# Two attentions of a decoder: where the softmax divides, and which operand of the context product moves

**Profiler page.** The page is one execution under the profiler, slowest core; times in us unless marked ns, Lnnn a source line. Parts: engine busy times, 40 slices in busy tenths (PEclk is TensorE's granted clock), DMA queues, the critical chain, the costliest instruction groups (busy, mean ns, idle before and its releaser), DMA issues. The chain is left out here.

```text
span 807.9 us, 16514 instructions; the slowest of 8 cores (794.4 to 807.9 us)
## 1 busy us (share of the span) xinstructions
PE 694.8 (86%) x6804; PEld 529.9 (66%) x6804; DVE 440.9 (55%) x941; ACT 325.8 (40%) x725; POOL 186.2 (23%) x189
## 2 busy tenths in 40 slices
PE   1969988888879898898888579999999997788998
PEld 1748777777858677777687355566656894445665
DVE  0659776886859677742234576666565144232111
ACT  1853552146332363222232366666566114432222
POOL 1004004410343004422114123333233002221111
PEclk9989999899998899896789799999999996857999
DMA  6050020202011021614200730000000494000700
GB/s 190 14 211 1 3 107 1 107 3 106 1 64 45 3 81 51 195 34 135 93 2 1 268 85 1 1 2 1 1 2 1 130 346 173 1 0 1 278 15 7
DMA packets 11162, 55.71 MB, mean 69 GB/s; under 512 B 2576, under 2 KB 4240, under 8 KB 6864
## 3 DMA queue, kind: packets, MB, share of 16 engines
q1 hardware_dynamic: 10944, 54.39, 19.7%
q10 hardware_dynamic: 144, 0.26, 0.1%
HBM read 54.46 MB, written 0.13 MB: 68 GB/s over the span
## 5 line engine op out<-in xcount | busy, mean ns | idle before, releaser
L1163 DVE SCALAR_TENSOR_TENSOR dn_ct<-dn_raw,dn_cw,dn_ct 128x256 f32<-128x256 f32 x192 | 88.5, 527 | 1.9 <-ACT dn_ct L988 1.7
L1642 POOL TENSOR_SCALAR mla_prob<-mla_prob,mla_rec 128x1601 f32<-128x1601 f32 x32 | 51.4, 1605 | 119.7 <-DVE mla_rec L1714 119.7
L709 PE MATMUL bank<-xnT,dn_w 128*128 128x256 f32 x256 | 68.0, 421 | 1.8 <-issue 1.0
L1690 DVE TENSOR_REDUCE mla_nh<-bank 128x1 f32<-128x800 f32 x64 | 60.5, 986 | 10.6 <-PE bank L1572 10.3
L709 PEld LDWEIGHTS bank<-xnT,dn_w 128*128 128x128 f32 x256 | 52.2, 211 | 11.1 <-issue 1.4
L1572 PE MATMUL bank<-mla_rot,mla_q 64*128 64x400 f32 (+1 forms) x256 | 54.8, 536 | 2.8 <-DVE mla_q L1560 1.6
L977 ACT ACTIVATE dn_raw<-bank 128x512 f32<-128x512 f32 x32 | 18.9, 596 | 94.5 <-PE bank L709 76.1
L1238 DVE TENSOR_TENSOR dn_Ec<-bank,dn_masks 128x512 f32<-128x512 f32 x40 | 26.2, 687 | 53.9 <-PE bank L806 53.8
L1606 PE MATMUL bank<-mla_PT,mla_kv 128*64 128x256 f32 (+1 forms) x416 | 51.1, 386 | 2.0 <-ACT mla_cT L1654 2.0
L1666 ACT ACTIVATE mla_prob<-bank,mla_nm 128x800 f32<-128x800 f32 x32 | 29.8, 930 | 56.0 <-DVE mla_nm L1693 56.0
L1588 PE MATMUL bank<-ident,mla_prob 128*128 128x128 f32 x384 | 48.2, 273 | 2.6 <-DVE mla_PT L1703 2.6
(11 more groups left out here) (273 smaller groups left out, 1430.0 us busy)
## 6 DMA issues: line engine op xcount, KB each, us to landing
moe_ring<-in_m_w SPq DMA_DIRECT2D x16, 1152.0 KB, 15.1
dn_w<-in_dn_w SPq DMA_DIRECT2D x4, 2048.0 KB, 8.5
dn_wz<-in_dn_wz SPq DMA_DIRECT2D x4, 1024.0 KB, 6.7
dn_wo<-in_dn_wo SPq DMA_DIRECT2D x4, 1024.0 KB, 5.9
fold_square<-in_mla_square SPq DMA_DIRECT2D x4, 768.0 KB, 5.2
fold_wide<-in_mla_wide SPq DMA_DIRECT2D x4, 640.0 KB, 4.1
fold_low<-in_mla_low SPq DMA_DIRECT2D x1, 1536.0 KB, 7.2
ffn_gate<-in_f_gate SPq DMA_DIRECT2D x1, 1024.0 KB, 6.5
```

The source lines that it names most:

```text
L709: last = nc.tensor.matmul(m.bank[:, bank, SEQ * a:SEQ * a + SEQ], w[:, k, 2 * hf + a, HW * ch:HW * ch + HW], m.xnT[:, k, :], start=(k == 0 ...
L1163: t.scalar_tensor_tensor(out=ct[s][:, ch, j], in0=raw[:, ch, j, i:i + SEQ], scalar=cw[s][:, j, ch, i:i + 1], in1=ct[s][:, ch, j], op0=ALU. ...
L1642: self.nc.gpsimd.tensor_scalar(self.prob[:, u % 2, :], self.prob[:, u % 2, :], self.rec[:, u % 2:u % 2 + 1], 1.0, ALU.mult, ALU.mult).then ...
L1690: nc.vector.tensor_reduce(self.nh[:, u % 2, half:half + 1], m.bank[:, 2 * half:2 * half + 2, 0:width], mybir.AxisListType.XY, ALU.max, neg ...
```

**Old kernel.**

| what | value |
|---|---|
| time, median of 3 | 807.48 us (803.55 to 812.51) |
| profiled execution: its own time, its span | 809.69 us, 807.9 us |
| spans of the cores | 794.4 to 807.9 us |
| TensorE matmul busy, weight load busy | 694.8 us (86%), 529.9 us (66%) |
| VectorE, ScalarE, GpSimd busy | 440.9, 325.8, 186.2 us |
| first score mask to the end of the last output product, first attention | 667.32 to 694.99 us |
| the same, second attention | 702.11 to 730.89 us |

**Task.**

```python
scores = jnp.einsum('bkgtd,bksd->bkgts', Qg, K) * scale
scores = jnp.where(causal, scores, jnp.finfo(scores.dtype).min)
attn = jax.nn.softmax(scores, axis=-1)
out = jnp.einsum('bkgts,bksd->bkgtd', attn, V)
out = out.reshape(B, N_Q_HEAD, T, HEAD_SIZE).transpose(0, 2, 1, 3).reshape(B, T, N_Q_HEAD * HEAD_SIZE)
return out @ Wp.T
```

**Patch.** The exponentials are transposed and copied as they are. The values hold 17 columns to a head, the last of them ones, and now move past the exponentials, which are the weights; each context lands with its sum beside it, queries on the partitions, all 16 heads in one bank. After the last group VectorE takes 16 reciprocals and multiplies all contexts by them; TensorE transposes the result in two parts, ScalarE copies it, and two output products (two instructions each) follow. The accumulated sums of ScalarE, the multiplication on GpSimd and the context copies of each group are gone, and the output weights are packed to 256 rows instead of 512. VectorE copies its half of a transposed group one unit earlier in its queue.

```diff
-        self.V = [... [P, C, self.VH[a], WIDE_HD] ...]
+        self.V = [... [P, C, self.VH[a], HD + 1] ...]
...
     def turn(self, pe, a, j):
-        pe.wait_ge(self.s_pn, UNITS_A * a + j + 1)
+        pe.wait_ge(self.s_ex, UNITS_A * a + j + 1)
...
     def contexts(self, pe, a, g):
-        if g:
-            pe.wait_ge(self.s_ot, n)
-        for c in range(C):
-            for r in range(GH):
-                last = self.nc.tensor.matmul(self.m.bank[WIDE_HD * r:WIDE_HD * r + WIDE_HD, 6, 0:P],
-                                             self.V[a][:, c, (GH * g + r) * self.VH[a] // (G * GH), :],
-                                             self.PT[:, g % 2, c, r, :], start=(c == 0), stop=(c == C - 1))
+        for r in range(GH):
+            h = GH * g + r
+            for c in range(C):
+                last = self.nc.tensor.matmul(self.sums[:, h, :], self.PT[:, g % 2, c, r, :],
+                                             self.V[a][:, c, h * self.VH[a] // (G * GH), :], start=(c == 0), stop=(c == C - 1))
         last.then_inc(self.s_pv, 1)
...
+    def outputs(self, pe, a):
+        pe.wait_ge(self.s_on, a + 1)
+        for k in range(KD):
+            last = self.nc.tensor.transpose(self.m.bank[:, 4, P * k:P * k + P],
+                                            self.O[:].rearrange("p h n -> p (h n)")[:, P * k:P * k + P], self.m.ident[:, 0, :])
+        last.then_inc(self.s_oo, 1)
+        pe.wait_ge(self.s_ot, a + 1)
+        for k in range(KD):
+            last = self.nc.tensor.matmul(self.m.bank[:, 7, 0:D], self.OT[:, k, :], (self.att, self.xat)[a].held["wo"][:, k, :],
+                                         start=(k == 0), stop=(k == KD - 1))
+        last.then_inc(self.s_y, 1)
...
             if j >= 2 and j % 2 == 0:
                 self.contexts(pe, a, j // 2 - 1)
-            if j >= 3 and j % 2:
-                self.outputs(pe, a, (j - 3) // 2)
         self.contexts(pe, a, G - 1)
-        self.outputs(pe, a, G - 1)
+        self.outputs(pe, a)
...
-            last = self.nc.scalar.activation(self.S[:, h, :], self.S[:, h, :], ACT.Exp, bias=self.nm[:, h:h + 1], scale=-1.0,
-                                             accum_out=self.tot[:, h:h + 1])
+            last = self.nc.scalar.activation(self.S[:, h, :], self.S[:, h, :], ACT.Exp, bias=self.nm[:, h:h + 1], scale=-1.0)
...
+    def vector_contexts(self, dve, a):
+        dve.wait_ge(self.s_pv, G * a + G)
+        self.nc.vector.reciprocal(self.rec[:], self.sums[:, :, HD]).then_inc(self.s_rc, 1)
+        dve.wait_ge(self.s_rc, a + 1)
+        self.nc.vector.tensor_tensor(self.O[:], self.sums[:, :, 0:HD], self.rec[:].unsqueeze(2).to_broadcast([P, G * GH, HD]),
+                                     ALU.mult).then_inc(self.s_on, 1)
...
     def vector_softmax(self, dve, a):
-            if j >= 1:
-                self.reciprocals(dve, a, j - 1)
-            if j >= 4 and j % 2 == 0:
-                self.vector_turned(dve, a, j - 3)
-        self.reciprocals(dve, a, UNITS_A - 1)
-        self.vector_turned(dve, a, UNITS_A - 3)
+            if j >= 3 and j % 2:
+                self.vector_turned(dve, a, j - 2)
         self.vector_turned(dve, a, UNITS_A - 1)
+        self.vector_contexts(dve, a)
...
-    def gpsimd_softmax(self, pool, a):
-        for j in range(UNITS_A):
-            pool.wait_ge(self.s_rc, UNITS_A * a + j + 1)
-            for h in (2 * j, 2 * j + 1):
-                last = self.nc.gpsimd.tensor_scalar(self.S[:, h, :], self.S[:, h, :], self.rec[:, h:h + 1], 1.0,
-                                                    ALU.mult, ALU.mult)
-            last.then_inc(self.s_pn, 1)
```

More of the change, by code:

```diff
@@ L1823, in __init__ @@
         (self.s_q, self.s_qs, self.s_k, self.s_kp, self.s_kk, self.s_zero, self.s_v, self.s_vc, self.s_ck, self.s_cc,
-         self.s_sc, self.s_nm, self.s_ex, self.s_rc, self.s_pn, self.s_pt, self.s_pa, self.s_pd, self.s_pv, self.s_ot,
+         self.s_sc, self.s_nm, self.s_ex, self.s_rc, self.s_on, self.s_pt, self.s_pa, self.s_pd, self.s_pv, self.s_oo, self.s_ot,
          self.s_y, self.s_x) = (m.sem(f"att_{n}") for n in (
-             "q qs k kp kk zero v vc ck cc sc nm ex rc pn pt pa pd pv ot y x").split())
+             "q qs k kp kk zero v vc ck cc sc nm ex rc on pt pa pd pv oo ot y x").split())
         self.VH = (att.held["wv"].shape[-1] // HD, xat.held["wv"].shape[-1] // HD)
-        self.V = [ctx.enter_context(nc.sbuf_tensor(f"att_V{a}", [P, C, self.VH[a], WIDE_HD], F32)) for a in range(2)]
+        self.V = [ctx.enter_context(nc.sbuf_tensor(f"att_V{a}", [P, C, self.VH[a], HD + 1], F32)) for a in range(2)]
         self.ctx_kT = ctx.enter_context(nc.sbuf_tensor("ctx_kT", [P, G, SEQ], F32))
@@ L1833, in __init__, with ones @@
         self.prod = self.PT[:].rearrange("p v c r n -> p v (c r n)").rearrange("p v (g t) -> p v g t", g=G)
-        self.OT = arena.place("att_OT", [P, G, P])
-        self.nm, self.tot, self.rec = (arena.place(f"att_{n}", [P, G * GH]) for n in ("nm", "tot", "rec"))
+        self.O, self.OT = arena.place("att_O", [P, G * GH, HD]), arena.place("att_OT", [P, KD, P])
+        self.nm, self.rec = (arena.place(f"att_{n}", [P, G * GH]) for n in ("nm", "rec"))
+        self.sums = m.bank[:, 6, 0:G * GH * (HD + 1)].rearrange("p (h n) -> p h n", n=HD + 1)
     def kT(self, a):
         return self.ctx_kT if a else self.own_kT
-    def zeros(self, pool):
+    def ones(self, pool):
         for a in range(2):
-            self.nc.gpsimd.memset(self.V[a][:, :, :, HD:WIDE_HD], 0.0).then_inc(self.s_zero, 1)
+            self.nc.gpsimd.memset(self.V[a][:, :, :, HD:HD + 1], 1.0).then_inc(self.s_zero, 1)
     def queries(self, pe, a):
@@ L1907, in contexts @@
         pe.wait_ge(self.s_pd, n + 1)
-        if g:
-            pe.wait_ge(self.s_ot, n)
-        for c in range(C):
-            for r in range(GH):
-                last = self.nc.tensor.matmul(self.m.bank[WIDE_HD * r:WIDE_HD * r + WIDE_HD, 6, 0:P],
-                                             self.V[a][:, c, (GH * g + r) * self.VH[a] // (G * GH), :],
-                                             self.PT[:, g % 2, c, r, :], start=(c == 0), stop=(c == C - 1))
-        last.then_inc(self.s_pv, 1)
[L1917 to L1922, removed]
+        for r in range(GH):
[3 more added lines that the diff above has]
+                                             self.V[a][:, c, h * self.VH[a] // (G * GH), :], start=(c == 0), stop=(c == C - 1))
+        last.then_inc(self.s_pv, 1)
+    def outputs(self, pe, a):
[9 more added lines that the diff above has]
+        last.then_inc(self.s_y, 1)
     def tensor_softmax(self, pe, a):
@@ L1989, in scalar_turned, with scalar_contexts @@
         self.nc.scalar.activation(dst, src, ACT.Copy).then_inc(self.s_pa, 1)
-    def scalar_contexts(self, act, a, g):
-        act.wait_ge(self.s_pv, G * a + g + 1)
-        self.nc.scalar.activation(self.OT[:, g, :], self.m.bank[:, 6, 0:P], ACT.Copy).then_inc(self.s_ot, 1)
+    def scalar_contexts(self, act, a):
+        act.wait_ge(self.s_oo, a + 1)
+        self.nc.scalar.activation(self.OT[:], self.m.bank[:, 4, 0:KD * P].rearrange("p (k t) -> p k t", k=KD),
+                                  ACT.Copy).then_inc(self.s_ot, 1)
     def scalar_softmax(self, act, a):
@@ L1999, in scalar_softmax @@
                 self.scalar_turned(act, a, j - 2)
-            if j >= 5 and j % 2:
-                self.scalar_contexts(act, a, (j - 5) // 2)
         self.scalar_turned(act, a, UNITS_A - 2)
-        self.scalar_contexts(act, a, 2)
-        self.scalar_contexts(act, a, 3)
+        self.scalar_contexts(act, a)
     def vector_queries(self, dve):
@@ L2029, in masked @@
                                             accum_out=self.nm[:, h:h + 1]).then_inc(self.s_nm, 1)
-    def reciprocals(self, dve, a, j):
-        dve.wait_ge(self.s_ex, UNITS_A * a + j + 1)
-        self.nc.vector.reciprocal(self.rec[:, 2 * j:2 * j + 2], self.tot[:, 2 * j:2 * j + 2]).then_inc(self.s_rc, 1)
+    def vector_contexts(self, dve, a):
[4 more added lines that the diff above has]
+                                     ALU.mult).then_inc(self.s_on, 1)
     def vector_turned(self, dve, a, j):
@@ L2304, in _ @@
                 norms.gpsimd(pool, LN2[t])
-            atts.zeros(pool)
+            atts.ones(pool)
             for u in range(UNITS):
@@ L2312, in _ @@
                 norms.gpsimd(pool, LN4[t])
-            atts.gpsimd_softmax(pool, 0)
             norms.gpsimd(pool, OWN5)
-            atts.gpsimd_softmax(pool, 1)
             norms.gpsimd(pool, OWN6)
@@ L2470 @@
     arrays["a1_wk"] = np.stack([both(keys, v, v) for v in range(2)], 3)
-    def outputs32(w):
-        wide = np.zeros((G, GH, WIDE_HD, D), w.dtype)
-        wide[:, :, :HD] = w.T.reshape(G, GH, HD, D)
-        return wide.reshape(G, P, D).transpose(1, 0, 2)
-    arrays["a1_wv"], arrays["a1_wo"] = tiles(inputs["L1_attn_Wv"].T), outputs32(inputs["L1_attn_Wp"])
```

(3 more changed lines are left out.)

**Estimate beforehand.** TensorE in the two attentions, waiting on short chains through other engines, was taken as the bound. Periods and start saved, the end lost: net about 3.6 us an attention, 807.5 - 7.2 = 800.3 us, range 791 to 811.

**Outcome.** Run time went up by 1.6%.

The kernel after takes 822.59 us (median of five) against 807.48 us before. The ratio is 1.0157 with a 95% interval of 1.0116 to 1.0199, so it is slower by about 12.7 us. Ratios and differences here go by the fast runs alone, without runs in which the cores of a die had a lower clock (843.07 and 879.96 us of the five). The result lies on the side of the rival, and beyond the range of 791 to 811 us.

A forecast was written before the change was run, and what follows sets the result against it.

The forecast's parts named there:

- the rival: Both attentions: clock stays at 0.50, unhidden loads cost 3.5 us a group, time 812 us; chance of over 1% slower 0.05.
- the period of 8.33 us: Attention loop before: one group of four heads recurs every 8.33 us, TensorE waiting on other engines; predicted 6.0 to 7.5 us.
- The start of an attention: Start of each attention: GpSimd's multiplication, exposed there at 0.94 us a pair of heads, goes; saves about 1.3 us.
- over three periods of an attention 2.5 to 7 us: Groups within each attention: each takes 0.8 to 2.3 us less, over three periods 2.5 to 7 us saved.
- The upper bound: Context products of a group: 3.1 us, double the full-clock price, taken for half the clock.
- the middle: Each attention: net saving of 1.4 to 5.9 us, taken as about 3.6 us, 7.2 us for both.
- its lower bound: Context products of a group: 1.6 us at the full clock, within a group of 6.0 to 7.5 us.
- 4.4 us of scores and transposes: TensorE work that stays in each group: two scores and transposes, 2 x (1.15 + 1.05) = 4.4 us.
- the end loses about 2.4 us: End of each attention: longer last contexts, then division, two transposes, one copy and four products in series; loses about 2.4 us.

**Why the prediction was wrong.**

The main cause of the loss: with the exponentials as weights, each group's contexts need 16 float32 loads of the full 128 columns, and take 3.2 to 3.6 us at the 1.2 GHz level (a granted clock of 0.50), where the old order (values as weights, 32 columns) took 1.0 to 1.1 us. Only the first group of the first attention ran at 1.00, in 1.69 us. Over eight groups the chain of waits has 25.7 us of contexts against 8.0 us. With the exponentials and the values in bfloat16 and nothing else changed, they fell to 2.3 us on the slowest core, still at the low clock, and the kernel from 1.0157 to 0.9838 of the time before. The few moving columns are not what is paid for: with 96 in place of 17 the same 16 instructions took 3.36 us in place of 3.23 us at that clock.

On the slowest core of each profile (us, from the chain of waits; an interval is from the start of one group's contexts to the start of the next one's):

| part | before | after | difference |
|---|---|---|---|
| first attention: first mask to first contexts | 8.45 | 4.86 | -3.6 |
| its three intervals, first to fourth contexts | 17.49 | 17.32 | -0.2 |
| start of the fourth contexts to the end of the output products | 1.73 | 7.62 | +5.9 |
| from there to the first mask of the second attention | 7.12 | 12.24 | +5.1 |
| second attention: first mask to first contexts | 8.98 | 7.48 | -1.5 |
| its three intervals | 17.75 | 19.44 | +1.7 |
| start of the fourth contexts to the end | 2.05 | 7.62 | +5.6 |

They add up to +13.0 us; 12.7 us were measured.

- **What the change removes.** The prediction had TensorE freed of GpSimd's multiplication, of the accumulator reads and of each group's context copy and output product. This held: the period of 8.33 us became 7.62 us with no wait left. With this half of the change alone, and the division left out, the kernel ran at 0.9886 of the time before. The start of an attention was to save 1.3 us; it saved 1.5 us in the second and 3.6 us in the first, where the clock was still at 1.00 up to the first contexts.
- **The step that failed most: "over three periods of an attention 2.5 to 7 us" saved.** The three intervals saved 0.2 us in the first attention and lost 1.7 us in the second. The count was wrong: only one interval of an attention is the period of 8.33 us with its waits. In the second attention the three were 8.33, 6.46 and 2.96 us, and became 7.62, 6.37 and 5.45 us. The last had been TensorE work with almost no wait (0.05 us), so only an output product of 0.85 us fell away there, and the dearer contexts came through. The price was wrong too: contexts were taken as 1.6 to 3.1 us a group, from a product of 64 columns with 0.39 us for four and double that at half the clock. Measured were 1.69 us at 1.00 and 3.23 to 3.58 us at 0.50. The upper bound was nearly right, but the sum took the middle, and its lower bound put contexts at the full clock beside 4.4 us of scores and transposes at the low one, though the loop had stood at 0.50 in the profile before.
- **The next step: "the end loses about 2.4 us".** It lost 5.9 and 5.6 us. The last contexts stand with nothing to hide them, 3.58 us in place of 0.68 and 0.98 us; then come 4.0 us of division, transposes, copy and products where 1.1 us stood. The small steps alone lost more than the 2.4 us.
- **A term that was missing.** The prediction has nothing for the work between the attentions. Before, the clock came back to 1.00 at the end of the first attention; after, it stayed at 0.50, so the context keys, values and queries took 9.2 us in place of 4.8 us. With 96 columns moving in place of 17, the first attention ran at 1.00 and the kernel came level with before (0.9972), though on the slowest core this work between stayed slow.
- **The rival**, to which the forecast gave 0.05 for a loss of over 1%, had the right mechanism: a clock that stays at 0.50, 3.5 us of loads a group, and the last ones exposed. Its 812 us fell short: it had no term for the work between the attentions (5.1 us) and too little for the ends. The profile before, at 0.50 in the loop, spoke for it.

The Trainium skill, "TensorE: Matmul & The Clock Gate", section "LDWEIGHTS (loading the stationary operand)", has a load cost its columns divided by 1.2 in ns, whatever the rows; by that I estimate 107 ns for 128 columns. The trace agrees at the clock of 1.00, where 16 loads with their products took 1.69 us, or 106 ns each. At 0.50 the measured 0.20 us decides.

Moving the division isn't the cause: with the division put back where it was, and the swapped operands and the end behind the loop kept, the kernel took 831.36 us (1.028), slower still. What remains open is what in TensorE's work brought its clock back in some stretches and not in others: with 96 columns moving, the slowest core held 1.00 for 19 us of the first attention and 0.50 for most of the second, and its cores differ. How the fall in bfloat16 splits between cheaper loads and half the instructions was not parted. How much of the loss the serial end makes by itself was read from the chain (3 us an attention, beside the last contexts) and not run alone.

**What to carry to other kernels.**

Which operand is the weight is priced by the load: when few columns moved past each weight here, the product cost a full load, so hold the narrow operand, or try a wide one in a type whose load is cheap. Before a saving per period is multiplied, count in the trace how often the period with its waits occurs. Price new work at the clock that the stage has in the profile, and list what follows the stage too: a stretch that keeps the clock low makes its neighbours pay. Work gathered behind a loop must be priced with the loop's last, unhidden steps and not only its own small ones.

**What the runs showed of the hardware.**

- A float32 product is two instructions, each with its own load. With 128 columns of weights and 17 moving, one instruction costs 0.106 us at the full clock and 0.20 us at half (1.69 and 3.23 us for 16), and 96 moving columns cost nearly the same (1.76 and 3.36 us).
- In bfloat16 the same product is one instruction, and costs 0.025 us at the clock of 0.50 (0.20 us for 8): an eighth per instruction, a sixteenth per product.
- Float32 instructions whose weights are 32 columns wide, four side by side, with 128 columns moving, cost 0.063 us each at 0.50 (1.01 us for 16).
- With 17 columns moving, the granted clock was 0.50 through 35 us of the second attention, of which TensorE was busy 31.75 us. With 96 columns moving it was 1.00 through 19 us of the first attention (busy 16.17 us) and 0.50 through 26 us of the second (busy 25.49 us).
